# The normalised residual input y0: made by ScalarE in pair 4 of the batch before, instead of by VectorE in pair 0

**Trace summary.** One profiled execution on the slowest core, in us unless ns is written; L12 is line 12 of the kernel. 1 busy time (PEld: TensorE's weight loads), 2 busy tenths in 40 slices (PEclk: granted clock), 3 DMA queues, 4 the chain that ended last, 5 costly groups with the idle time before them and its releaser, 6 DMA issues.

```text
span 525.1 us, 19242 instructions
## 1 busy us (share of the span) xinstructions
PE 504.4 (96%) x8294; PEld 419.7 (80%) x8294; DVE 404.2 (77%) x1105; ACT 328.5 (63%) x655; POOL 156.7 (30%) x177
## 2 busy tenths in 40 slices
PE   5989899989999999999999999999999999999996
PEld 5668677878888878888888888888888887788876
DVE  5779788787688886897778976788768885678754
ACT  4657666667556676566746775567755667567452
POOL 5004330343133430433305322143403342033322
PEclk9989999999999999999999999999999999999999
DMA  7100000000000000000000000000100000000101
GB/s 221 26 3 22 4 2 23 2 2 3 2 22 2 2 22 11 14 4 23 1 21 3 3 22 1 22 2 4 22 1 2 3 17 6 3 2 2 24 1 40
DMA packets 11906, 8.10 MB, mean 15 GB/s; under 512 B 1456, under 2 KB 11312, under 8 KB 11824
## 3 DMA queue, kind: packets, MB, share of 16 engines
q1 hardware_dynamic: 10992, 6.49, 4.6%
q10 hardware_dynamic: 832, 0.39, 0.3%
HBM read 4.79 MB, written 2.10 MB: 13 GB/s over the span
## 4 chain that ended last, share of the span: by engine, by line
PE 63%; DVE 19%; ACT 11%; issue 4%; POOL 1%; DMA 0%; DVEq 0%; ACTq 0%
PE pr_k L514 6%; PE sc L663 6%; DVE probs L1182 6%; PE pr_q L514 5%; PE avs L681 5%; PE avs L700 4%; PE mx L497 4%; PE pr_k L627 3%; PE mx L466 3%; PE ks L644 3%; PE mx L468 2%; PE mx L467 2%; PE sc L514 2%; PE avs L514 2%; PE avs L689 2%
## 5 line engine op out<-in xcount | busy, mean ns | idle before, releaser
L371 POOL TENSOR_TENSOR oT_lo<-oT,oT_hi 128x512 fp32r<-128x512 f32 x63 | 81.5, 1294 | 155.7 <-ACT oT L1009 155.6
L1182 DVE TENSOR_TENSOR probs<-sc,causal 128x512 f32<-128x512 f32 x128 | 82.2, 684 | 7.9 <-PE sc L663 7.7
L1166 DVE SCALAR_TENSOR_TENSOR kT<-e_k,r_k 128x512 f32<-128x512 f32 x64 | 44.2, 690 | 27.1 <-ACT r_k L977 27.1
L1166 DVE SCALAR_TENSOR_TENSOR qT<-e_q,r_q 128x512 f32<-128x512 f32 x64 | 44.4, 693 | 20.3 <-ACT r_q L984 19.2
L983 ACT ACTIVATE e_q<-pr_q 128x512 f32<-128x512 f32 x64 | 38.3, 599 | 34.2 <-PE pr_q L514 34.2
L663 PE MATMUL sc<-qT,kT 64*64 64x128 f32 (+1 forms) x2048 | 55.5, 247 | 0.0
L995 ACT ACTIVATE k_rows<-pr_k 128x384 f32<-128x384 f32 x64 | 31.5, 492 | 31.0 <-PE pr_k L627 31.0
L663 PEld LDWEIGHTS sc<-qT,kT 64*64 64x64 f32 x2048 | 49.5, 135 | 1.5 <-issue 1.5
L976 ACT ACTIVATE e_k<-pr_k 128x512 f32<-128x512 f32 x64 | 38.5, 601 | 18.0 <-PE pr_k L514 18.0
L1195 DVE TENSOR_TENSOR o_rows<-avs,rden 128x512 f32<-128x512 f32 x64 | 44.3, 692 | 2.2
L700 PE MATMUL avs<-v_aug,probs 128*64 128x65 f32 x1024 | 43.9, 228 | 0.0
(11 more groups left out here) (240 smaller groups left out, 1249.0 us busy)
## 6 DMA issues: line engine op xcount, KB each, us to landing
x_in<-in_L_attn_x SPq DMA_DIRECT2D x15, 64.0 KB, 2.6
x_in<-in_L_attn_x SPq DMA_DIRECT2D x7, 128.0 KB, 2.1
out<-x SPq DMA_DIRECT2D x7, 128.0 KB, 1.8
out<-x SPq DMA_DIRECT2D x14, 64.0 KB, 2.1
w_raw<-in_L_attn_Wv SPq DMA_DIRECT2D x1, 512.0 KB, 4.0
w_raw<-in_L_attn_Wk SPq DMA_DIRECT2D x1, 512.0 KB, 4.7
w_raw<-in_L_attn_Wq SPq DMA_DIRECT2D x1, 512.0 KB, 5.5
wo_raw<-in_L_attn_Wo SPq DMA_DIRECT2D x1, 512.0 KB, 6.9
```

The costliest lines, as they stand in the source:

```text
L371: pool.tensor_tensor(oT_lo[:, p, :], oT[:, p % 2, :], oT_hi[:, p, :].bitcast(F32), ALU.subtract) \
L1166: dve.scalar_tensor_tensor(to[:, p % 3, :], e[:], 1.0, r[:], ALU.min, ALU.add).then_inc(phi_set, 1)
L1182: dve.tensor_tensor(probs[:, p % 2, e, :, :].rearrange("p (n m) t -> p n m t", n=2), sc[e][:].rearrange("p (n m t) -> p n m t", n=2, t=P), ...
```

**Timings so far.**

| | before |
|---|---|
| median of 3 runs | 526.81 us (526.07 to 526.94) |
| profiled execution, its own time | 526.9 us |
| span of the profile | 525.1 us |
| TensorE busy | 504.4 us, 96% |
| VectorE busy | 404.2 us, 77% |
| ScalarE busy | 328.5 us, 63% |
| GpSimd busy | 156.7 us, 30% |
| chain that ended last | TensorE 63%, VectorE 19%, ScalarE 11%, issue 4% |

**Reference program.**

```python
def reference(x, ...):                       # x: (8, 512, 128)
    x = x + 0.5 * ffn(layernorm(x), weight)            # x1; ffn multiplies by sign(weight)
    x = x + attn_block(layernorm(x), ...)              # y0 = layernorm(x1)
    x = x + 0.5 * ffn(layernorm(x), weight)

def attn_block(x, ...):                      # x is y0
    x = x + linear_attention(layernorm(x, ln1_g, ln1_b), Wq, Wk, Wv, Wo)   # 16 heads of 64, phi = elu + 1
    h = layernorm(x, ln2_g, ln2_b)
    return x + gelu(h @ Wf1) @ Wf2
```

**Change tried.** The call that normalises y0 in pair 0 leaves VectorE for every batch but batch 0. GpSimd makes a bias, minus mean times inverse root, once per batch behind the two inverse roots. ScalarE then writes y0 of the next batch as scale times x1 plus bias, in four operations, in pair 4 (pair 5 in the turn of batch 0). The attention residual waits on a semaphore for it.

```diff
+        shift_product, shift = sb("shift_product", [P, NC]), sb("shift", [P, NC])
...
+            def shift_of_y0(a):
+                if a > 1:
+                    pool.wait_ge(y0_set, a - 1)
+                pool.wait_ge(rstd_set["in"], a + 2)
+                pool.tensor_tensor(shift_product[:], moments["in"][:, :, 0], rstd["in"][:], ALU.mult) \
+                    .then_inc(shift_product_set, 1)
+                pool.wait_ge(shift_product_set, a)
+                pool.tensor_scalar(shift[:], shift_product[:], -1.0, None, ALU.mult).then_inc(shift_set, 1)
...
                     if p == ffn1_slot(turn) + 1 and a is not None:
                         second_inverse_root(a + 2)
                         inverse_root("in", a + 2)
+                        shift_of_y0(a)
...
                     if p == 6 and a is not None:
                         attention_input(turn)
+                    if p == 4 + (b == 0) and a is not None:
+                        act.wait_ge(shift_set, a)
+                        for c in range(NC):
+                            last = act.activation(y0_all[:, a % KEPT, c * D:(c + 1) * D],
+                                                  x1_all[:, a % KEPT, c * D:(c + 1) * D], ACT.Identity,
+                                                  bias=shift[:, c:c + 1], scale=rstd["in"][:, c:c + 1])
+                        last.then_inc(y0_set, 1)
                     if p == 4 and turn.back is not None:
                         copy_from_mx(turn, "wo", yT)
...
             def attention_residual(turn):
                 c = turn.back
                 dve.wait_ge(mx_filled, turn.mx("wo_T"))
+                if c > 0:
+                    dve.wait_ge(y0_set, c)
...
                 for p in range(NP):
-                    if p == 0 and b > 0:
-                        normalise("in", b + 2, x1_all[:, b % KEPT, :], y0_all[:, b % KEPT, :])
                     if p == 0 and late is not None:
                         mlp_residual_sum(turn)
...
+            dve.wait_ge(y0_set, B - 1)
             for g in range(2):
                 dve.wait_ge(tail_yT_turned, g + 1)
```

More of the change, by code:

```diff
@@ L202, in macaron_kernel @@
         ones_set = sem("ones_set")
+        shift_product_set, shift_set, y0_set = sem("shift_product_set"), sem("shift_set"), sem("y0_set")
         swap_set = sem("swap_set")
```

**Outcome.** The kernel needs nearly the same time, 0.49% more.

| | before | after |
|---|---|---|
| median | 526.30 us (525.95 to 526.94, 5 runs) | 529.08 us (528.23 to 529.50, 5 runs) |
| ratio to before, 95% interval | | 1.0049 (1.0034 to 1.0064) |
| profiled execution, its own time | 526.9 us | 528.2 us |
| span of the profile | 525.1 us | 526.0 us |
| VectorE busy | 404.2 us | 398.2 us |

The change costs 2.8 us. (A ratio here compares all runs of two kernels and is not the quotient of their medians.) VectorE's busy time falls by 6.0 us and ScalarE's rises by 8.7 us. On the chain that ended last, VectorE and ScalarE change places.

What follows compares the result with a forecast made beforehand. The prediction took TensorE to bound most of the span, with short hand-overs to VectorE and ScalarE. It summed 526.8 us + 1.0 cost - 0.4 gain to about 527.4 us, range 525.5 to 529.2 us.

Steps and rivals of the forecast that it cites:

- full cost of 1.7 us: Upper end of the predicted cost over seven batches, 0.4 to 1.7 us, from ScalarE's added work in pair 4.
- What leaves pair 0: Pair 0: four VectorE normalising operations, 1.11 us in sequence, release almost nothing earlier; gain over seven batches 0 to 0.7 us.
- Four ScalarE operations of 1.2 to 1.6 us push yT: Pair 4: the operations run ahead of the yT copy, so TensorE stands 0.15 to 0.55 us.
- Of TensorE's delay 0.4 us is absorbed and 0 to 0.2 us passes through VectorE: At VectorE's kT, which follows r_k: 0.4 us of the delay is absorbed, 0 to 0.2 us passes through.
- Batch 1 pays about 0.4 us: Batch 1 has no second-FFN normalising on VectorE, so TensorE's delay may count whole, about 0.4 us.
- The GpSimd operations lie where GpSimd idles: The two small GpSimd operations that make the bias lie in GpSimd's idle time; no size given.
- The strongest way to the other side: VectorE carries the chain in pairs 0 and 1: 0.3 us back in each of seven batches, pair 4 absorbs everything, 524.7 us.

**Why the prediction was right in its range, and too low in its sum.**

It named 527.4 us in a range of 525.5 to 529.2 us, and "no difference or a shade slower". Measured were 529.08 us, 0.49% over the kernel before: within the range, near its top, and slower by more than the 0.2% that had a chance of 0.35. The range was wider than the terms behind it: with the full cost of 1.7 us and no gain at all they reach 528.5 us. That 529.08 us still fell inside owes something to luck.

**The main cause.** In pair 4 ScalarE makes y0 in four operations (1.64 us) ahead of its copy of yT, the result that TensorE takes next, and TensorE, which works in a fixed order, stands idle until it is there (2.0 us in six waits over the span, against none before). With only those two ScalarE statements exchanged and all the rest of the change kept, the kernel took 526.18 us against 526.44 us of before on the same chip, ratio 1.0002. With the four operations taken out it took 526.62 us, ratio 1.0000. With two of the four kept ahead of yT (0.88 us) it took 526.42 us, ratio 1.0001: the first 0.88 us fit into the room that ScalarE had, and the cost lies in what exceeds it. In the last two y0 is left out wholly or by half and x1 is added in its place.

Point by point:

- **What leaves pair 0, VectorE's normalising of 1.11 us a batch, gives almost nothing: right in kind, too generous in size.** It gave 0 to 0.7 us and counted 0.4 us in the sum. With y0 made by no engine and only the bias kept on GpSimd, the batches gained 0.14 us together by the trace, and without the bias 0.18 us (VectorE's masking of the scores of pair 7 came 0.06 us early in batch 0 and 0.24 us early in batch 7). Before, the residual sum already idled 0.23 us for TensorE's product; after, it idles 1.25 us for the same product.
- **Four ScalarE operations of 1.2 to 1.6 us push yT past the moment when TensorE needs it: right, a little small.** They took 1.64 us, just over the top end, and TensorE came to its turning of yT 0.49 us late (293.71 against 293.05 and the 0.17 us by which that batch ran late), inside the 0.15 to 0.55 us foreseen. It happened in six batches, not in the seven of the sum: the turn of batch 0 has no yT.
- **Of TensorE's delay 0.4 us is absorbed and 0 to 0.2 us passes through VectorE: this is the step that failed.** The absorption was right, 0.38 us of slack between ScalarE's r_k and VectorE's kT. The delay was followed as far as this kT in pair 5, where 0.20 us passed, the very end of the bound. It did not ask what TensorE's own queue would do behind. Where VectorE next waited for TensorE, in pair 6, another 0.13 us came out: 0.33 us a batch in place of at most 0.2, in five batches, and 0.20 us in batch 1. That is 5 x 0.33 + 0.20 = 1.85 us, where the sum had a cost of 1.0 us for everything; with ScalarE's order exchanged both steps were gone. That the 0.13 us is TensorE's backlog is read from the timelines, where TensorE was still 0.31 us behind at its turning of the output rows; only the two steps together were tested.
- **Batch 1 pays about 0.4 us, since VectorE has less to do: wrong.** It paid 0.20 us at kT like the others, since there too kT had started 0.38 us after r_k ended (110.69 and 110.31), and nothing in pair 6. That it has no rows of the second FFN for TensorE to turn in pair 5 is the likely reason for the latter; it was not tested by itself.
- **The GpSimd operations lie where GpSimd idles: wrong in batch 0.** There they pushed GpSimd's next operation, of 1.28 us, into VectorE's normalising, which took 1.38 us in place of 1.11 us and delayed the batch by 0.27 us. With the two operations taken out as well the step was gone.
- **The strongest way to the other side, VectorE on the chain in pair 0 or 1 with 0.3 us a batch to win: did not happen.** No batch gained over 0.10 us there.

The traces account for 1.94 us up to the last batch: 1.85 in pairs 5 and 6, 0.27 in batch 0, less about 0.2 net from pair 0 and small drifts. At the end of the span 1.74 us of it is left. The spans of all runs differ by 2.2 us (medians 526.8 us after, 524.6 us in 27 runs before). Their clocks differ too: the profiled run of the changed kernel has 526.0 us at a mean granted clock of 0.999, 1.7 us over the 524.3 us in the median of the 14 runs of before at 0.998 or more, while its other four runs have 526.7 to 527.2 us at 0.997. What the clock cost in those four is in no trace. Another 0.5 us of the 2.8 us lies outside the span: time less span is 2.2 to 2.4 us in four of the changed kernel's five runs and 1.7 to 1.9 us in all runs of before and of the kernels in which y0 is half made or not made. With ScalarE's order exchanged it is 2.2 to 2.4 us in three of eleven runs and 1.8 us in the others. Its cause was not found.

**What to carry to other kernels.**

Work moved to an idle engine should stand behind whatever another engine is about to wait for, not ahead of it: the same 1.64 us a batch made the kernel 2.8 us slower than before in one place (1.85 us of it followed through the traces to this cause), and not measurably slower one statement later. Read from the trace when the consumer takes the next result of that engine (here 1.1 us after it was ready). In this kernel work within that room was free (0.88 us); what exceeds it has to be followed through every later meeting of the engines, not only the first. Taking work off an engine that then waits for another gains only what stood between it and that wait.

**What the runs showed of the hardware that was not expected.**

ScalarE took 487 ns on average for 128x128 from SBUF to SBUF with a per-row bias and a per-row scale (28 operations), where the same size with a bias and a constant scale took 395 ns. VectorE had made the same rows in 343 ns each. Whether the scale alone makes the difference was not tested. From ScalarE's groups after, shapes kept apart (busy us, mean ns, idle us before):

```profile
L1076 ACT ACTIVATE y_all<-x_all,shift,rstd_in 128x128 f32<-128x128 f32 x28 | 11.5, 487 | 0.0
...
L1144 ACT ACTIVATE kT<-r_k,moments_ffn 128x128 f32<-128x128 f32 x2 | 0.7, 394 | 1.2 <-DVE moments_ffn L1167 1.2
```

VectorE's normalising of 128x128 in SBUF is held up by a GpSimd operation that already runs, and until just behind its end. The four operations of batch 0 by themselves, after (ns min/median/max):

```profile
L1175 DVE TENSOR_SCALAR rows_of_ln<-x_all,moments_in,rstd_ln x4: 334/334/609, 52.9 to 54.0; 128x128 f32<-128x128 f32 x4
```

Only the first is long, 609 ns where the others take 334 ns. It starts at 52.92 and ends at 53.53, 0.08 us behind the end of GpSimd's low half at 53.45; the other three run at full speed. It is not the only place: in this trace seven normalising operations started while GpSimd's low half or residual sum ran, all seven ended 0.08 to 0.09 us after GpSimd did, and they took 523 to 967 ns according to how much of GpSimd's operation was still to come. The trace before has six of them; the one in batch 0 came with the change. One, at 132 us after:

```profile
131.67 1.29 POOL L379 TENSOR_TENSOR x<-y,x_all 128x512 f32<-128x512 f32 x1
```

```profile
L1175 DVE TENSOR_SCALAR rows_of_ffn<-x_in,moments_ffn,rstd_ffn x4: 334/336/925, 132.1 to 133.5; 128x128 f32<-128x128 f32 x4
```

The Trainium skill, "SBUF — State Buffer", section "SBUF: two separate sides", says that VectorE and GpSimd share a pair of ports by an exclusive lock: between a GpSimd operation and a VectorE operation in a two-port mode or with two SBUF inputs, whichever starts first has the pair for the whole instruction and the other is blocked. This trace agrees in that each of the seven was held to the end of the other engine's operation while its neighbours kept their 334 ns. It does not show which mode VectorE was in; and since they ended only 0.08 us behind GpSimd, and not a full 334 ns, part of their own time had passed by then.
